# The gathers of one group of features start only when the rows of the group ahead of it have landed

## What was changed

Ahead of the gathers of each group but the very first, GpSimd waits on the semaphore of the group ahead of it (the last group of the tile before, where the group is a tile's first), for the count that is reached when all of that group's rows have landed. There are 16 x 5 groups, so 79 such waits. Nothing else differs.

```diff
                 for g, features in enumerate(GROUPS):
                     if t >= TILE_SLOTS:
                         is_filled(pool, "rows", t - TILE_SLOTS, g)
+
+                    if t or g:
+                        bt, bg = (t, g - 1) if g else (t - 1, NGR - 1)
+                        pool.wait_ge(gathered[bt % TILE_SLOTS][bg], (bt // TILE_SLOTS + 1) * 16 * len(GROUPS[bg]))
                     for f in features:
                         pool.indirect_dma_start(
                             out=emb[:, t % TILE_SLOTS, f, :], out_offset=None, in_=gather_tables[f],
```

## The program it belongs to

```python
e = jnp.stack([tbl_0[ids[:, 0]], ..., tbl_26[ids[:, 26]]], axis=1)      # (2048, 27, 128)
x = jnp.einsum('bfd,bgd->bfg', e, e).reshape(B, 27 * 27)[:, TRIL_IDX]   # 351 pairs
h = jnp.concatenate([r_bottom_mlp_out, x, r_bottom_mlp_out], axis=1)
h = jnp.maximum(h @ W_top1 + b_top1, 0.0)                               # 607 -> 512
h = jnp.maximum(h @ W_top2 + b_top2, 0.0)                               # 512 -> 256
y = h @ W_top3
```

## Where the time went without the edit

| | |
|---|---|
| median of 3 runs | 445.52 us (443.76 to 447.79) |
| profiled execution, its own time | 443.55 us |
| its span | 441.7 us |
| granted TensorE clock, mean | 0.985 of full speed |
| TensorE matmul busy | 386.0 us, 87% |
| GpSimd busy | 306.9 us, 69% |
| VectorE, ScalarE busy | 180.4 us, 155.7 us |
| DMA queue of the gathers | 9024 packets, 17.91 MB, 15.9% of 16 engines |

### Its profile

How to read it: one execution, slowest core, us unless ns; L and a number is a source line. 1 busy time by engine, 2 the same in 40 slices (tenths; PEclk the granted TensorE clock), 3 DMA queues, 4 the chain that set the end, 5 groups by cost and what they waited for, 6 DMA issues and landing times.

```text
span 441.7 us, 8110 instructions
## 1 busy us (share of the span) xinstructions
PE 386.0 (87%) x3200; PEld 368.3 (83%) x3200; DVE 180.4 (41%) x291; ACT 155.7 (35%) x251; POOL 306.9 (69%) x288
## 2 busy tenths in 40 slices
PE   0064896999999999999999999999999999999937
PEld 0064886998899898999899899989899899989835
DVE  1166845671327411760347331740367133741000
ACT  2132344215431444134522543135421543244402
POOL 6778557877778777877788777877787777840050
PEclk9997899999999999999999999999999999999979
DMA  7958636325332532345232533253332533211020
GB/s 215 209 151 205 149 94 208 96 59 175 91 97 53 172 91 72 80 96 161 66 98 53 170 96 76 72 165 98 74 82 59 174 87 97 53 37 42 9 48 1
DMA packets 46356, 45.61 MB, mean 103 GB/s; under 512 B 34797, under 2 KB 37416, under 8 KB 45296
## 3 DMA queue, kind: packets, MB, share of 16 engines
q1 hardware_dynamic: 34804, 26.09, 22.3%
q0 software_dynamic: 9024, 17.91, 15.9%
q10 hardware_dynamic: 2492, 1.12, 1.1%
HBM read 39.52 MB, written 5.55 MB: 102 GB/s over the span
## 4 chain that ended last, share of the span: by engine, by line
PE 82%; DMA 4%; ACT 4%; SPq 3%; DVE 3%; issue 2%; ACTq 1%
PE work L306 37%; PE gram L331 21%; PE work L371 6%; PE work L317 6%; PE work L356 3%; PE work L358 3%; PE work L357 3%; ACT h L536 3%; SPq L230 3%; DMA inter<-in_tbl 2%; PE work L379 2%; DMA h<-in_W_top 1%; ACT embT L406 1%; DMA h<-in_tbl 1%; DVE tab_lo L420 1%
## 5 line engine op out<-in xcount | busy, mean ns | idle before, releaser
L278 POOL DMA_INDIRECT emb<-in_tbl,ids_all x272 | 300.5, 1105 | 90.9 <-issue 80.5
L306 PE MATMUL work<-onehot,tab_hi 125*128 125x256 f32 x672 | 166.2, 289 | 33.7 <-DVE onehot L432 32.5
L432 DVE TENSOR_SCALAR onehot<-ids_bc,row_idf 125x1024 fp32r<-125x1024 int32 (+1 forms) x208 | 134.5, 664 | 93.0 <-PE work L306 92.6
L306 PE MATMUL work<-onehot,tab_lo 125*128 125x256 f32 x672 | 164.8, 286 | 0.0
L306 PEld LDWEIGHTS work<-onehot,tab_hi 125*128 125x128 f32 x672 | 131.2, 195 | 34.2 <-issue 27.5
L306 PEld LDWEIGHTS work<-onehot,tab_lo 125*128 125x128 f32 x672 | 131.3, 195 | 0.0
L331 PEld LDWEIGHTS gram<-embT 128*108 128x108 f32 x1024 | 99.6, 175 | 13.2 <-issue 8.8
L331 PE MATMUL gram<-embT 128*108 128x104 f32 x1024 | 102.1, 259 | 7.8 <-ACT embT L406 6.0
L512 ACT COPY inter<-gram 108x832 f32<-108x832 f32 x64 | 54.5, 851 | 55.9 <-PE gram L331 54.6
L504 ACT COPY embT<-work 128x512 f32<-128x512 f32 x40 | 30.0, 813 | 123.7 <-PE work L306 123.7
L356 PE MATMUL work<-x_hi,w_hi 128*128 128x256 f32 (+1 forms) x128 | 38.0, 297 | 7.1 <-DVE x_lo L457 7.1
(11 more groups left out here) (30 smaller groups left out, 149.2 us busy)
## 6 DMA issues: line engine op xcount, KB each, us to landing
ids_bc<-in_sel_ids SPq DMA_DIRECT2D x8, 1280.0 KB
grams<-inter SPq DMA_DIRECT2D x64, 84.5 KB
emb<-in_tbl,ids_all POOLq DMA_INDIRECT x272
inter<-in_tbl SPq DMA_DIRECT2D x5, 448.0 KB
h<-in_tbl SPq DMA_DIRECT2D x3, 448.0 KB
inter<-in_tbl SPq DMA_DIRECT2D x2, 560.0 KB
bot<-in_bottom SPq DMA_DIRECT2D x8, 128.0 KB
packed<-grams SPq DMA_DIRECT2D x46, 4.0 KB
```

The lines of the kernel that those rows point to most:

```text
L278: pool.indirect_dma_start(out=emb[:, t % TILE_SLOTS, f, :], out_offset=None, in_=gather_tables[f], in_offset=bass.IndirectOffsetOnAxis(ap= ...
L306: mm = nc.tensor.matmul(out, part[0:k, CHUNK_AT[f] + c, :], onehot[0:k, at % RING, i * HALF:(i + 1) * HALF], start=(c == 0 and i % 2 == 0 ...
L432: nc.vector.tensor_scalar(onehot[0:k, at % RING, 0:len(four) * HALF], ids_bc[0:k, four[0]:four[-1] + 1, :].rearrange("p i n -> p (i n)"), ...
```

## Timing with the edit

Run time went up by 35.4%.

| | before | after |
|---|---|---|
| median, 10 runs each | 445.99 us (440.7 to 448.18) | 607.47 us (599.38 to 614.27) |
| ratio of the times | | 1.354, 95% interval 1.346 to 1.362 |
| span of the profiled execution | 441.7 us | 603.6 us |
| granted TensorE clock, mean | 0.985 | 0.839 |

The kernel is slower by 35%. The profiled execution stretched by 161.9 us. Five of the ten executions after the change were slow ones, over 1.5% above the fastest; the ratio is taken from the fast ones alone, whose median is 602.15 us.

What follows compares the result with a forecast made beforehand. GpSimd was to bound the kernel: last gather ending at 542 us, plus 2.3 us landing, 1 us transposes and 33.5 us tail, giving 579 us of span, 581 us of time; with some 2 us for clock, predicted 582 us (535 to 635).

Steps and rivals of the forecast that it cites:

- What bounds the kernel: TensorE sets the pace before (busy 386.0 of 441.7 us), GpSimd almost as full; after the change GpSimd bounds the kernel.
- The landing, not the wait: GpSimd stands still from the end of a group's last gather until its rows have landed, at 79 new waits.
- The slack: What GpSimd can give before the kernel slows: about 15 + 9 = 24 us, 0.3 us per new wait.
- The size of one wait: GpSimd's stop after a group's last gather: 2.3 us, 2.0 us net of the usual 0.3 us stretch.
- The gathers' own durations: GpSimd's 272 gathers fill its 390 us apart from 8.7 us of waits and 80.5 us of stretches; kept unchanged.
- The tail: From the end of the last transposes to the span's end: 33.5 us as before, some 2 us more at less clock.
- the sum of 542 us: End of the last gather: 392.9 us before, less 8.7 us of vanishing TensorE waits, plus 79 x 2.0 = 158 us.

## Looking back

### Why the prediction was right, and where its terms were off

The prediction was 582 us (535 to 635), slower with a chance of 0.98; the time was 607.47 us. The mechanism was right and the time within the range. The main cause of the 35% is that GpSimd, which issues the gathers almost without a break, now stands still from the end of each group's last gather until its rows have landed and it has gone on: 79 times, 2.71 us on average, 214.2 us in all.

- **What bounds the kernel.** It was said that TensorE set the pace before (busy 386.0 of 441.7 us), but that GpSimd was almost as full, and that after the change GpSimd would set it. Right. With the new waits kept and half of the one-hot matmuls left out, TensorE was busy for 378.4 us instead of 424.7, but GpSimd's waits still summed to 214.6 us; the kernel went to 589.0 us only because its gathers themselves had become 18.7 us shorter.
- **The landing, not the wait.** Right: with 78 waits of the same kind, each for the group two ahead, the kernel took 444.85 us, ratio to the kernel before 0.998 (0.994 to 1.002).
- **The slack.** It was put at 24 us, 0.3 us for each wait: 8.7 us of waits for TensorE that vanish and 15 us of lead of the last gather over its use. The idea was right, the sum 4 us too large. Of the 8.7 us, 7.22 are one wait, ahead of the gather at 59.12 us; the other five are plain stretches of 0.30 us that the profile put down to TensorE:

```profile
59.12 0.94 POOL L278 DMA_INDIRECT emb<-in_tbl,ids_all  x1 [7.22 <-PE work L317]
```

  So 6.9 us of real waiting could vanish. And the 15 us ran from the end of the last gather to the end of its transposes; with only the 15 waits between tiles the kernel took 456.4 us, the last gather started 23.0 us later and the transposes behind it ended 9.9 us later, so the lead was 13 us. That makes 20 us.
- **The size of one wait.** This is the term that was off. The prediction took 2.3 us, from a load that GpSimd issued (2.5 us to landing) and a store (1.88 us). The median was 2.36 us, near it, but the mean 2.71 us, and the sum asks for the mean: (2.71 - 2.3) x 79 = 32 us too few. That even the median was near was partly luck: from the end of the gather to its landing it takes only 1.53 us in a quiet stretch, less than the load and the store suggested, and 0.72 us pass until GpSimd goes on, for which the sum had no term. Seven of the long ones follow the seven later loads of the broadcast ids, 1.28 MB each: with the load made only once, these seven waits fell by 12.3 us, all 79 summed to 196.8 us, and the ratio to the kernel before fell from 1.354 to 1.328. Other long ones (7.3, 4.1 and 7.0 us) lie in the first 42 us, while the tables are being loaded; what lengthened them was not tried.
- **The gathers' own durations.** They were taken as fixed, but fell from 300.5 to 287.3 us, which gave back 13.2 us. Before, 54 gathers took 1.3 us or more, and 51 of them overlapped a step in which VectorE writes one-hots; after the change 39 did, 36 of them beside such a step. The likely reason is that GpSimd now stands still for part of these stretches; no run tried it by itself.
- **The tail.** 33.5 us plus some 2 us for a lower granted clock was right: 35.9 us. Between 560 and 567 us, where TensorE waited 6.06 us for the last rows, the granted clock was 0.50 (1.2 GHz), and 0.68 in the 5.2 us behind it; in the same stretch before it was 1.00 (2.4 GHz).

So the sum of 542 us for the end of the last gather missed 565 us by 23 us: 36 us too little waiting, 13 us too much gathering. Of the 36 us, 32 are the size of the wait, 2 the plain stretches counted among the 8.7 us, and 2 the stretches inside the groups, which became a little longer. That the gathers became shorter was luck for the forecast; without it the miss would have been a half larger.

On the transfer time, the Trainium skill, page DMA: Bandwidth & Descriptors, section "Anatomy of one DMA — SWDGE (gpsimd) path", gives about 2.0 us fixed plus the bytes at 436 GB/s, which makes an estimate of 2.15 us for the 64 KiB of a gather. By the trace it is 2.4 us at least and 2.6 us in the median, from the gather's start; the measurement decides. The same section says that most of the fixed part is completion latency; no run here splits it.

### What to carry to other kernels

Before putting a wait for a landing on the engine that issues the gathers, count how often it is met and how much that engine has to spare: here 79 waits of 2.7 us met 20 us of slack. A wait kept one group further back cost nothing here, since at 71 of 78 its rows had landed by the time it was reached. And price a wait by its mean under the kernel's own traffic, not by the median of a quiet transfer.

### What the runs showed of the hardware that was not expected

- Between the landing of a group and GpSimd's next gather 0.72 us pass (559.64 to 560.36 us), while TensorE starts within 0.04 us of a landing. So a third of a quiet stop of 2.28 us on GpSimd comes after the landing. A wait that is already met shows no such delay: with each wait moved one group further back, 71 of the 78 left the stretch between two gathers at its usual 0.30 to 0.32 us, and the kernel was no slower.
- A gather takes 0.94 us alone, 1.61 us beside one-hot steps of VectorE that are 0.76 us long with 0.20 us between them, and 1.02 us beside 23 such steps without a gap. The Trainium skill, page SBUF — State Buffer, section "SBUF: two separate sides", describes a port pair that GpSimd and some kinds of VectorE instructions (those in a 2-port mode) hold in turn, each for a whole instruction, so that a gather's descriptors can wait for VectorE. The lengthening beside the one-hot steps fits that; whether they run in such a mode no run here shows. That the denser work lengthens a gather less was seen in the traces, and its cause was not tried. It is worth more than it looks: with half the matmuls left out and no waits, the 272 gathers took 25.6 us less.
